# Expert stage: eight row buffers, the second group's rows gathered in the last gate steps, residual rows added from a staging buffer

### Which function is being tuned?

```python
logits = x @ gate_w.T
probs = jax.nn.softmax(logits.astype(jnp.float32), axis=-1)
sel = jnp.argmax(probs, axis=-1)                 # one of two experts per token
top_w = jnp.take_along_axis(probs, sel[:, None], axis=-1)
g = jnp.einsum('td,efd->etf', x, w_gate)         # D = 2048, FF = 8192
u = jnp.einsum('td,efd->etf', x, w_up)
h = jax.nn.silu(g) * u
y = jnp.einsum('etf,edf->etd', h, w_down)
out = jnp.einsum('etd,te->td', y, onehot * top_w)
# and around it: x = x + ffn(layernorm(x)); 2048 tokens on each core
```

### What was edited?

Group 0's eight row gathers go to eight buffers: the old `xg` space, the two `cpw` buffers and the accumulator `yac[8]`, the last three of which are used in group 1 only. Group 1's first eight row gathers are issued beside the first eight weight gathers of group 0's last chunk, the ninth at its third down-weight gather (`loc == ng + 2`), and the transposes stand between the first seven down steps (of eight). Chunk 0 now writes `yac` without adding; the residual row of unit k is gathered later into one float32 buffer `xrow` (the old `xg` space) at chunk 1 + k//2, ahead of the add at block 4 of that chunk (even k) or at block 0 of the next (odd k). Each such gather waits until the add before it is done. Group 0's results leave as whole rows in group 1's chunk 0.

```diff
+NXG = 8
...
+        def add_of(k):
+            return (1 + k // 2, 4) if k % 2 == 0 else (2 + k // 2, 0)
+
+        rows_at, add_at = {}, {}
+        for gi in range(len(GROUPS)):
+            for k in range(len(gunits[gi])):
+                rows_at.setdefault((gi, 1 + k // 2, 1 if k % 2 == 0 else 13), []).append(k)
+                add_at.setdefault((gi,) + add_of(k), []).append(k)
+
         tp_at = {}
         for gi in range(1, len(GROUPS)):
-            n_st = len(dsteps[gi - 1])
+            n_st = len(dsteps[gi - 1]) - 1
             for j in range(len(gunits[gi])):
                 tp_at.setdefault((gi - 1, (j * n_st) // len(gunits[gi])), []).append((gi, j))
 
...
             wsl = Ep(nc.sbuf_tensor("wsl", [128, NSLOT * 2 * H], BF16))
             h1 = Ep(nc.sbuf_tensor("h1", [128, FC * 128], BF16))
             cpw = [Ep(nc.sbuf_tensor(f"cpw{i}", [128, 2 * H], BF16)) for i in range(2)]
-            xg = [Ep(nc.sbuf_tensor(f"xg{i}", [128, H], BF16)) for i in range(2)]
+            xgt = Ep(nc.sbuf_tensor("xgt", [128, 2 * H], BF16))
             tmp4 = [Ep(nc.sbuf_tensor(f"tmp4{i}", [128, 512], BF16)) for i in range(2)]
             tabu = Ep(nc.sbuf_tensor("tabu", [128, 2 * NU], F32))
             idxt = Ep(nc.sbuf_tensor("idxt", [128, NU], I32))
...
             py = [Ep(nc.psum_tensor(f"py{i}", [128, 512], F32)) for i in range(4)]
             blk = Ep(nc.Block())
             tpv = [pg[i][:].bitcast(BF16) for i in range(2)]
+            yspare = yac[usl - 1][:].bitcast(BF16)
+            xg = [t_[:, i * H:(i + 1) * H] for t_ in (xgt, cpw[0], cpw[1], yspare) for i in range(2)]
+            xrow = xgt[:].bitcast(F32)
 
             def xs_of(off, size):
                 return xs[:, NK * off * 128:NK * (off + size) * 128].rearrange("p (k t) -> p k t", k=NK)
...
                     q = n_xg[0]
                     n_xg[0] += 1
                     u = gunits[gi][j]
-                    if q >= 2:
-                        g.wait_ge(s_tp, 2 * (q - 1))
+                    if q >= NXG:
+                        g.wait_ge(s_tp, 2 * (q - NXG + 1))
+                    if gi >= 1 and q % NXG < 2:
+                        g.wait_ge(s_xadd, ulead[gi])
                     g.indirect_dma_start(
-                        out=xg[q % 2][:], out_offset=None, in_=xln_d,
+                        out=xg[q % NXG], out_offset=None, in_=xln_d,
                         in_offset=bass.IndirectOffsetOnAxis(ap=idxt[:, u:u + 1], axis=0)
-                    ).then_inc(s_xg[q % 2], 16)
+                    ).then_inc(s_xg[q % NXG], 16)
 
                 def wait_used(gi, p, tl):
                     k, c = used[(gi, p, tl)]
...
                         in_offset=bass.IndirectOffsetOnAxis(ap=idxw[:, 2 * gi + i:2 * gi + i + 1], axis=0),
                         element_offset=block_of(p) * 128 * 2 * H).then_inc(s_ws[n % NSLOT], 16)
 
-                def gather_y(gi, j):
+                def gather_x1(gi, j):
                     u = gunits[gi][j]
-                    held = sum(j < len(gg) for gg in gunits[:gi])
-                    if held >= 1:
-                        g.wait_ge(s_sc[j], 64 * held)
+                    k = ulead[gi] + j
+                    if k >= 1:
+                        g.wait_ge(s_xadd, k)
+                    g.wait_ge(s_tp, 2 * ulead[gi + 1])
                     g.indirect_dma_start(
-                        out=yac[j][:], out_offset=None,
+                        out=xrow, out_offset=None,
                         in_=x1_d.rearrange("(t c) d -> t (c d)", c=4),
                         in_offset=bass.IndirectOffsetOnAxis(ap=idxt[:, u:u + 1], axis=0)
-                    ).then_inc(s_yg[j], 16)
+                    ).then_inc(s_xr, 16)
+
+                def scatter_rows(gi, j):
+                    u = gunits[gi][j]
+                    nu = len(gunits[gi])
+                    g.wait_ge(s_ye, 4 * NCH * ulead[gi] + (NCH - 1) * 4 * nu + 3 * nu + j + 1)
+                    g.indirect_dma_start(
+                        out=out_s.rearrange("(t c) d -> t (c d)", c=4),
+                        out_offset=bass.IndirectOffsetOnAxis(ap=idxt[:, u:u + 1], axis=0),
+                        in_=yac[j][:], in_offset=None).then_inc(s_sc[j], 16)
 
                 def scatter_y(gi, db, j):
                     u = gunits[gi][j]
...
                             if nb < n_all:
                                 gather_weights(nb)
                             nb += 1
-                            if ch == 0 and gi == 0 and loc < nu:
-                                gather_y(0, loc)
-                            if ch == 0 and gi >= 1:
-                                pu_ = len(gunits[gi - 1])
-                                if loc % 2 == 1 and loc // 2 < 3:
-                                    for j in range(pu_):
-                                        scatter_y(gi - 1, 1 + loc // 2, j)
-                                if 6 <= loc < 6 + nu:
-                                    gather_y(gi, loc - 6)
+                            for k in rows_at.get((gi, ch, loc), []):
+                                gather_x1(gi, k)
+                            if ch == 0 and gi >= 1 and loc < len(gunits[gi - 1]):
+                                scatter_rows(gi - 1, loc)
                             if ch == NCH - 1 and gi + 1 < len(GROUPS):
-                                if loc >= ng and (gi, loc - ng) in tp_at:
-                                    for a in tp_at[(gi, loc - ng)]:
-                                        gather_rows(*a)
-                                if gi == 0 and loc == ng - 1:
+                                if loc == 0:
                                     g.wait_ge(s_idx, 2)
-                                if loc == ng + nd - 1:
-                                    for j in range(nu):
-                                        scatter_y(gi, 0, j)
+                                if loc < min(NXG, len(gunits[gi + 1])):
+                                    gather_rows(gi + 1, loc)
+                                if loc == ng + 2:
+                                    for j in range(NXG, len(gunits[gi + 1])):
+                                        gather_rows(gi + 1, j)
                 gl = len(GROUPS) - 1
                 for db in range(4):
                     for j in range(len(gunits[gl])):
                         scatter_y(gl, db, j)
                 for j in range(usl):
-                    g.wait_ge(s_sc[j], 64 * sum(j < len(gg) for gg in gunits))
+                    g.wait_ge(s_sc[j], 16 * sum(j < len(gg) for gg in gunits[:gl]) + 64)
 
             @blk.scalar
             def _(s_):
...
                     s0 = slot_of(1, p, 0)
                     v.wait_ge(s_ws[s0], 16 * loads_of(1, p, 0))
                     v.wait_ge(s_ws[s0 + 1], 16 * loads_of(1, p, 1))
-                    if p >= 1:
+                    if p == 0:
+                        v.wait_ge(s_tp, 2 * ulead[2])
+                    else:
                         k, c = used[(1, p - 1, GROUPS[1][2])]
                         v.wait_ge(s_mu if k == 0 else s_my, c)
                     v.tensor_copy(cpw[1][:], wsl[:, bass.ds(sel + s0 * 2 * H, 2 * H)]).then_inc(s_cp[1], 1)
...
                             p = ch * NPB + b
                             if gi == 1 and p == 0:
                                 copy_for_one(0)
+                            for k in add_at.get((gi, ch, b), []):
+                                v.wait_ge(s_xr, 16 * (ulead[gi] + k + 1))
+                                v.wait_ge(s_ye, y)
+                                v.tensor_tensor(yac[k][:], yac[k][:], xrow, ALU.add).then_inc(s_xadd, 1)
+                                v.wait_ge(s_xadd, ulead[gi] + k + 1)
                             if b < FC:
                                 for (f, tl, off, w) in gsteps[gi]:
                                     if f != b:
...
                                     for j in range(off, off + size):
                                         u = gunits[gi][j]
                                         v.wait_ge(s_my, y + 1)
-                                        if ch == 0 and db == 0:
-                                            v.wait_ge(s_yg[j], 16 * sum(j < len(gg) for gg in gunits[:gi + 1]))
                                         yv = yac[j][:, db * 512:(db + 1) * 512]
-                                        v.scalar_tensor_tensor(yv, py[y % 4][:], tabu[:, 2 * u + 1:2 * u + 2],
-                                                               yv, ALU.mult, ALU.add).then_inc(s_ye, 1)
+                                        if ch == 0:
+                                            held = sum(j < len(gg) for gg in gunits[:gi])
+                                            if db == 0 and held:
+                                                v.wait_ge(s_sc[j], 16 * held)
+                                            v.tensor_scalar(yv, py[y % 4][:], tabu[:, 2 * u + 1:2 * u + 2],
```

(13 more changed lines are left out.)

### What did one profiled run look like?

One profiled execution on the slowest core, in us unless ns is written; L12 is line 12 of the kernel. 1 busy time (PEld: TensorE's weight loads), 2 busy tenths in 40 slices (PEclk: granted clock), 3 DMA queues, 4 the chain that ended last, 5 costly groups with the idle time before them and its releaser, 6 DMA issues.

```text
span 4279.3 us, 59624 instructions; the slowest of 8 cores (4239.3 to 4279.3 us)
## 1 busy us (share of the span) xinstructions
PE 3936.0 (92%) x22992; PEld 2157.5 (50%) x22992; DVE 1419.0 (33%) x2707; ACT 1098.6 (26%) x1380; POOL 531.1 (12%) x591
## 2 busy tenths in 40 slices
PE   6799999989928999999999994699999999999998
PEld 3555555544413444444444442365665657566564
DVE  5555555567610221211212211123223231322323
ACT  4355555551220000000000001122322323232232
POOL 1000000000031111111111110321111111111113
PEclk9899999999959999999999997899999999999999
DMA  7111111155959999999999993598777777777776
GB/s 122 30 31 31 32 34 34 33 113 147 188 111 208 170 158 153 152 153 152 152 153 153 152 153 88 118 215 161 134 137 137 136 131 134 134 137 138 134 133 156
DMA packets 89330, 539.22 MB, mean 126 GB/s; under 512 B 11952, under 2 KB 12336, under 8 KB 35520
## 3 DMA queue, kind: packets, MB, share of 16 engines
q0 software_dynamic: 76368, 489.95, 64.0%
q1 hardware_dynamic: 12688, 45.46, 4.9%
HBM read 937.68 MB, written 44.62 MB: 230 GB/s over the span
## 4 chain that ended last, share of the span: by engine, by line
PE 65%; DMA 5%; issue 2%; POOL 0%; ACT 0%; DVE 0%; DVEq 0%; POOLq 0%; ACTq 0%
PE py L1445 22%; PE pg L1424 20%; PE pu L1430 20%; PE pu L1416 3%; DMA xg<-xln_d,idxt 2%; DMA wsl<-wall,idxw 2%; DMA yac<-x_d,idxt 1%; PE pg L1386 0%; ACT xs L1267 0%; POOL wsl L1179 0%; PE pg L1452 0%; DVE yac L1370 0%; POOL out_s L1200 0%; DVEq L1313 0%; DVE idxt L1327 0%
## 5 line engine op out<-in xcount | busy, mean ns | idle before, releaser
L1424 PE MATMUL pg<-xs,wsl 128*128 128x512 bf16 (+1 forms) x4096 | 829.8, 356 | 24.8 <-DMA wsl<-wall,idxw 13.1
L1430 PE MATMUL pu<-xs,wsl 128*128 128x512 bf16 (+1 forms) x4096 | 817.6, 353 | 0.2 <-issue 0.2
L1445 PE MATMUL py<-wsl,hb 128*128 128x512 bf16 x3584 | 792.5, 383 | 6.3 <-DVE yac L1370 6.3
L1357 DVE TENSOR_TENSOR hb<-tmp,pu 128x384 bf16<-128x384 bf16 (+1 forms) x320 | 185.9, 581 | 1523.4 <-PE pu L1430 1485.5
L1179 POOL DMA_INDIRECT wsl<-wall,idxw x384 | 360.7, 939 | 2504.6 <-PE pu L1430 1487.3
L1370 DVE SCALAR_TENSOR_TENSOR yac<-py,tabu,yac 128x512 f32<-128x512 f32 x544 | 408.2, 751 | 615.0 <-PE py L1445 591.6
L1424 PEld LDWEIGHTS pg<-xs,wsl 128*128 128x128 bf16 x4096 | 402.9, 99 | 405.7 <-issue 45.2
L1298 ACT ACTIVATE tmp<-pg 128x384 bf16<-128x384 f32 (+1 forms) x320 | 163.5, 511 | 1707.8 <-PE pg L1424 1677.1
L1430 PEld LDWEIGHTS pu<-xs,wsl 128*128 128x128 bf16 x4096 | 401.3, 98 | 374.9 <-issue 1.3
L1445 PEld LDWEIGHTS py<-wsl,hb 128*128 128x128 bf16 x3584 | 353.3, 99 | 434.5 <-issue 21.6
L1276 ACT COPY cpw<-wsl 128x4096 bf16 x96 | 346.3, 3608 | 309.0 <-PE py L1445 308.4
(11 more groups left out here) (156 smaller groups left out, 2847.4 us busy)
## 6 DMA issues: line engine op xcount, KB each, us to landing
xt<-x_tm SPq DMA_DIRECT2D x16, 768.0 KB, 11.8
x_d<-xt SPq DMA_DIRECT2D x16, 768.0 KB, 17.7
xb<-x_fm POOLq DMA_DIRECT2D x16, 512.0 KB, 41.4
wq<-wqh POOLq DMA_DIRECT2D x16, 512.0 KB, 5.2
wi<-wip POOLq DMA_DIRECT2D x8, 1024.0 KB, 8.7
wf<-wfh POOLq DMA_DIRECT2D x16, 512.0 KB, 5.8
xln_d<-xlt SPq DMA_DIRECT2D x16, 512.0 KB
xb<-wod POOLq DMA_DIRECT2D x6, 1024.0 KB, 24.3
```

What stands on the lines that cost most here:

```text
L1357: v.tensor_tensor(dst, tmp4[n % 2][:, 0:w * 128], up, ALU.mult).then_inc(s_hm, 1)
L1424: mm = t.matmul(pg[n % 2][:, 0:w * 128], wt[:, k * 128:(k + 1) * 128], xv[:, k, ts], start=(k == 0), stop=(k == NK - 1))
L1430: mm = t.matmul(pu[n % 2][:, 0:w * 128], wt[:, H + k * 128:H + (k + 1) * 128], xv[:, k, ts], start=(k == 0), stop=(k == NK - 1))
L1445: mm = t.matmul(py[y % 4][:], hb[:, h0:h0 + 128], wt[:, c * 512:(c + 1) * 512], start=(c == 0), stop=(c == FC - 1))
```

### What were the times without the change?

| what | value |
|---|---|
| time, 3 runs | 4284.89, 4625.1, 4682.32 us (median 4625.1) |
| profiled execution, its own time | 4280.82 us |
| its span on the slowest core (core 1) | 4279.3 us (all cores: 4239.3 to 4279.3) |
| granted TensorE clock, mean of each core | 0.967 to 0.971 |
| PE busy | 3936.0 us (92% of the span) |
| DVE, ACT, POOL busy | 33%, 26%, 12% |
| chain that ended last | PE 65%, DMA 5%, issue 2% |
| DMA queue of the gathers and scatters | 489.95 MB, 64.0% of the 16 engines' span |

### What happened to the run time?

The edit saved 3.2% of the run time.

The changed kernel is faster: the ratio of its time to that of the kernel before is 0.968 (95% interval 0.9643 to 0.9718), about 137 us of 4284. Its profiled execution took 4137.66 us with a span of 4136.1 us, against 4280.82 and 4279.3 us before. Both spans are those of core 1, so the two traces can be set side by side. (In several runs one die ran at a lower clock: ratios and times, 4135.81 to 4168.44 us for the changed kernel, leave these runs out, and where a profiled execution was one of them only cores of the other die are read.)

What follows compares the result with a forecast made beforehand. TensorE was taken as the bound in both groups, with the DMA share close behind at 0.92 in group 0 and its gaps at the groups' ends. Sum: 4281 - 127 + 33 = 4187 us, range 4145 to 4240.

Steps and rivals of the forecast that it cites:

- what it gave back: Costs set against the 127 us gain: 27 us of stalls behind GpSimd plus 6 us for early row gathers and adds.
- Main cause: Between the last down steps TensorE waits 88.4 us in eight waits for row gathers; gathered blocks ahead, all 88 go.
- The clock in that stretch: Between the last down steps the clock is granted at 0.74; the down matmuls give back another 8 us.
- The first transposes: At the start TensorE waits 58.0 us; the first wait of 47.0 stays, and 8 of the other 11.0 are gained.
- Group 0's first chunk: Behind the start, 13.1 us of weight waits go, as the residual gathers among the weights move.
- The first chunk of group 1: From 2740 to 2940 us TensorE idles 14.3 us; 10 us of it are gained.
- the hold-up of GpSimd: Even residual-row gathers hold GpSimd some four tiles; 5 us stall at three places in group 0, 3 at four in group 1.
- The 6 us put on the early row gathers and the adds: Eight early row gathers fit the prefetch depth and adds fit VectorE's idle time; 6 us cost for both.

### Why was the prediction right, and which of its steps was not?

The prediction was 4187 us, range 4145 to 4240, faster. The kernel went to 0.968 of its time before, the profiled execution from 4280.8 to 4137.7 us. The direction held; the time came out at the lower edge of the range (0.968 of the 4281 us that the forecast starts from is 4144 us), as the gain was 143 us between the two profiled executions where 94 were forecast. A sum without what it gave back, 4281 - 127 = 4154 us, would have been nearer.

**Main cause: right.** The kernel before issued the row gathers of group 1 only at the end of the down step ahead of their transposes, so TensorE stood still for a whole transfer each time, 88.4 us in eight waits, all of it on the path that sets the end. Issued blocks ahead they cost no wait, and the change of groups (from the first down matmul of group 0's last chunk to group 1's first gate matmul) went from 170.7 to 66.2 us. With the eight buffers kept and only the late issue put back, 77.0 us of waits in seven came back and the stretch took 153.5 us. With the old two buffers and an issue one down step earlier it took 69.8 us. So the order of issue gives the gain, not the eight buffers.

**The clock in that stretch: mechanism right, size off.** Forecast was 8 us; the same 402 matmuls went from 80.4 to 63.9 us busy, 16.4 us, as the granted clock rose from 0.74 to 1.00.

**The first transposes: the forecast's 8 us came on half of the cores.** From the first table gather to the first gate matmul cores 4 to 7 took 42.1 to 46.1 us where they had taken 53.4 to 54.4. Cores 0 to 3 took 53.5 to 55.4 us where they had taken 53.6 to 55.9; on core 1, the slowest, it went from 55.9 to 55.4 us. On these four TensorE and ScalarE, which copies the transposed rows out, stand still together among the transposes, as here on core 1 of the changed kernel:

```profile
1259.58 1.01 ACT L1287 COPY xs<-pg 128x1024 bf16<-128x1024 bf16 x1 [6.30 <-remote]
```

"remote" stands for a releaser outside this core's trace; what it is stays open. Cores 4 to 7 have no such halt.

**Group 0's first chunk: size near, cause wrong in the main.** The forecast's 13 us of weight waits went, but not chiefly because the residual gathers left it. With these put back, cores 0 to 3 had no wait for weights (core 1 took 110.5 us, as with the change), and cores 4 to 7 had 2.3 to 4.4 us of them. What decides is how long before the first gate matmul GpSimd gets to the next weights. With two buffers its row gathers waited for the transposes, and the next weight gathers were issued 45.3 us after the first row gather (1228.9 to 1274.2 us), behind the first gate matmul; with eight buffers 20.6 us after (1233.0 to 1253.6 us), well ahead of it. The kernel with two buffers and earlier gathers for group 1 bears this out without an edit of its own: on two cores the first gate matmul happened to come 10 and 12 us after the first of those weight gathers, and they had 1.2 us of weight waits and none; on the other six it came before them, and they had 9.8 to 14.9 us. Core 1 gained 21.0 us, 13.1 in waits and 8 in matmuls at a lower clock.

**The first chunk of group 1: too small for the slowest core.** Forecast 10 us, measured 15.7 on core 1 and another 5.2 behind it; the other cores gained 1.5 to 32.5 us in it. Two parts of the change share in it. With the residual rows gathered in chunk 0 again, the stretch took 8.7 us more on core 1 and the rest of the group 19.2 us more. With the scatters in pieces again, it took 153 to 163 us instead of 125 on the four cores that are read. These are not terms that add up to 15.7, and on which cores the scatters in pieces cost time is open: before the change four cores had no gap with them. One reading is that the change needs the whole-row scatters because the scatters have lost the idle time between the groups; no run shows it, and the kernel with two buffers, which lost the same idle time and kept its scatters, had cores with 160.4 us and cores with 125.1 us.

**The step that failed** is the hold-up of GpSimd: the gather of an even residual row was taken to wait for an add that VectorE reaches only after the last down block, with GpSimd held for some four tiles each time, 27 us in all. GpSimd's loop issues six weight gathers before it starts, so at the place of block 0 in its program it works on weights that are three blocks ahead, and it reaches that place only when TensorE has finished block 0. The add that it waits for is done by then: it began at 1607.7 us and took 2.3, and the gather was issued at 1622.6 us without a wait. The forecast had put the gather three blocks too early. With the gathers moved to that very place, core 1 had 28.0 us of waits for weights in seven, and its ratio rose from 0.968 to 0.975. So the size of the waits was right for a kernel that isn't this one, and their price was not: the two stretches in which they stand grew by 51.7 us, as slower matmuls add 15.7 and smaller waits and the end of the kernel the rest. The 6 us put on the early row gathers and the adds also didn't come: group 0 took 1160.3 us both times from its first down matmul to the first one of its last chunk, with the DMA share at 0.95 instead of 0.92 from 1600 to 2000 us.

Forecast: 127 gained and 33 given back. Measured on core 1: 147.0 gained, nothing given back, and 3.8 us later at the first table gather.

### What carries over to other kernels?

When TensorE waits for a transfer at each of several steps, look first at what the issuing engine waits for ahead of it; a transfer one step earlier with two buffers brought 101 of 105 us, eight buffers with the old order 17. When you price a wait in an engine's program, work out what it has done by the time it gets there: a loop that primes six slots is six issues ahead in its data but not in its place in time, and a wait placed there is harmless that would bring 28 us of stalls six issues earlier. Set all the cores side by side before a stretch of one core is explained: here the first chunk of group 1 gained 1.5 us on one core and 32.5 us on another, and the cost that core 1 of one variant seemed to charge to the earlier gathers stood on two cores and not on the other six.

### What did the hardware show that was not expected?

In the changed kernel with bursts of eight scatters of 512 columns, TensorE stuttered in the midst of an accumulation, 23.8 us in 25 gaps on one core, with a granted clock of 0.83 from 2600 to 2640 us; with whole rows, one scatter behind each weight gather, there was no gap on any core, at a DMA share of 0.96 on core 1. In the bursts the DMA engines moved up to 417 GB/s and then stood idle for some microseconds:

```profile
DMA  5998999998400000009599999989899899999941
GB/s 75 197 197 258 417 393 365 342 290 239 164 14 0 0 0 0 0 0 122 94 225 197 206 215 178 178 169 206 112 178 187 211 389 407 393 346 309 286 140 47
```

That is core 5 of the kernel with the scatters in pieces, 2625 to 2660 us in 40 slices. The rate isn't what stops TensorE: core 5 of the kernel with two buffers moved up to 421 GB/s in such bursts (2630 to 2665 us) without a gap. What holds the matmuls is open. The Trainium skill, page "Runtime: NRT & Kernel Launch", section "Instruction fetch mechanics", says that each sequencer fetches its instructions through a DMA queue of its own, in blocks of 256 instructions. The trace shows one packet of such a queue in these 35 us; a late block would make one gap and not a gap at each matmul, so the page's rule alone doesn't account for the pattern, and no run here settles it.
